# Turning the normalised tokens of a pre-norm attention layer: six of eight token tiles stored and reloaded by transposing loads instead of turned by TensorE

### What does this kernel compute?

```python
def layer(x):                                   # x: 16 x 2048 x 1024
    n = _layernorm(x)
    Q, K, V = n @ wq, n @ wk, n @ wv            # 16 heads of 64
    local = _local_window_attn(Q, K, V)         # window of 256
    GQ = n @ wgq                                # 8 latent heads of 64
    GK, GV = pool(n @ wgk), pool(n @ wgv)       # means over 32 tokens: 64 latents
    rem = softmax(mask(GQ @ GK.T / 8)) @ GV @ r_out_w
    out = sigmoid(Q . gate_local_w) * local + sigmoid(Q . gate_remote_w) * rem
    x = x + out @ w_out
    h = _layernorm(x)
    for blk in range(3):                        # dequantised weights, low-rank addends
        y = gelu(_layernorm(_qlora_linear(h, 2 * blk)))
        h = _qlora_linear(y, 2 * blk + 1) + h
    return x + h
```

### What does the change do?

Blocks 4 to 7 (tile 1) are still turned by TensorE, at steps 0 to 3. Blocks 8 to 31 (tiles 2 to 7) are stored from A_XN to a scratch tensor in HBM at the start of the step after their normalisation, and each is read back by one transposing load, straight into the 4096-column buffer, one step later still (steps p = 1 to 4 of tile j). Both are issued on SyncE's queue. VectorE's next normalisation waits for the store of the block before, its pooling moves a step later and waits for the load, and the keys and values of tiles 2 to 7 wait for the loads. TensorE's `turn` and ScalarE's `turned` are not run for these blocks.

```diff
         def turn_at(g):
             j, p = divmod(g, 8)
-            return 4 * (j + 1) + p if p < 4 and j + 1 < NJ else None
+            return 4 + p if g < 4 else None
+
+        def turned_at(g):
+            j, p = divmod(g, 8)
+            return 4 * (j + 1) + p - 1 if j >= 1 and 1 <= p <= 4 and j + 1 < NJ else None
...
             def project(kind, w, g):
-                if p == 0:
+                if p == 0 and j < 2:
                     ...
+                elif p == 0:
+                    for i in range(4):
+                        t.wait_ge(tr_x[i], 16 * (j - 1))
...
             def norm_l(m):
                 v.wait_ge(rstd1, m + 1)
-                if m >= 5:
+                if 5 <= m <= 8:
                     u = junit["tp", m - 1]
                     v.wait_ge(u.filled, u.nth["tp", m - 1])
+                elif m > 8:
+                    v.wait_ge(st_xn1[(m - 1) % 2], 16 * ((m - 9) // 2 + 1))
...
             def pool_l(m):
                 j, i = divmod(m, 4)
-                u = junit["tp", m]
-                v.wait_ge(u.drained, u.nth["tp", m])
+                if m < 8:
+                    u = junit["tp", m]
+                    v.wait_ge(u.drained, u.nth["tp", m])
+                else:
+                    v.wait_ge(tr_x[i], 16 * (j - 1))
...
                 mask_a(g)
-                if p >= 1 and turn_at(g - 1) is not None:
+                if g >= 1 and turn_at(g - 1) is not None:
                     pool_l(turn_at(g - 1))
+                if turned_at(g - 1) is not None:
+                    pool_l(turned_at(g - 1))
...
+            def store_xn1(m):
+                q.wait_ge(xn_done, m + 1)
+                q.dma_start(xn1_d[m * 128:m * 128 + 128, :], a(A_XN, 1024)).then_inc(st_xn1[m % 2], 16)
+
+            def load_t(m):
+                j, i = divmod(m, 4)
+                q.wait_ge(st_xn1[m % 2], 16 * ((m - 8) // 2 + 1))
+                if i == 0:
+                    u = junit["q", 8 * (j - 2) + 7]
+                    q.wait_ge(u.filled, u.nth["q", 8 * (j - 2) + 7])
+                    q.wait_ge(pooled, 4 * (j - 1))
+                dst = a(axt(j), 4096).rearrange("p (c t) -> p c t", c=8)[:, :, i * 128:i * 128 + 128]
+                q.dma_start_transpose(dst, xn1_d[m * 128:m * 128 + 128, :]).then_inc(tr_x[i], 16)
...
             for s in range(8 * NJ):
                 j, p = divmod(s, 8)
+                if norm_at(s - 1) is not None and norm_at(s - 1) >= 8:
+                    store_xn1(norm_at(s - 1))
                 if resid_at(s - 1) is not None:
                     store_x2(resid_at(s - 1))
...
                 if j >= 1 and p == 3:
                     load_fb(8 * (j - 1) + 7)
+                if turned_at(s) is not None:
+                    load_t(turned_at(s))
```

More of the change, by code:

```diff
@@ L112, in build_program @@
     xn2_d = dscr("xn2", [NTOK, D])
+    xn1_d = dscr("xn1", [NTOK, D])
     w_d = [dscr("w0s", [128, 8192]), dscr("w1s", [128, 8192])]
@@ L196, in build_program @@
         ld_x7 = [sem(f"ld_x7{p}") for p in range(4)]
+        st_xn1 = [sem(f"st_xn1{p}") for p in range(2)]
+        tr_x = [sem(f"tr_x{i}") for i in range(4)]
         st_x2 = [sem(f"st_x2{p}") for p in range(2)]
@@ L343, in values @@
                     t.wait_ge(ld_w[f"wv{hf}"], 16)
-                tp = junit["tp", 4 * j + tc]
-                t.wait_ge(tp.drained, tp.nth["tp", 4 * j + tc])
+                if j < 2:
+                    tp = junit["tp", 4 * j + tc]
+                    t.wait_ge(tp.drained, tp.nth["tp", 4 * j + tc])
+                else:
+                    t.wait_ge(tr_x[tc], 16 * (j - 1))
                 u = junit["v", j, tc, hf] = nextj()
```

### What does the profiler show before the change?

The page is one execution under the profiler, slowest core; times in us unless marked ns, Lnnn a source line. Parts: engine busy times, 40 slices in busy tenths (PEclk is TensorE's granted clock), DMA queues, the critical chain, the costliest instruction groups (busy, mean ns, idle before and its releaser), DMA issues.

```text
span 1566.5 us, 27462 instructions; the slowest of 8 cores (1553.4 to 1566.5 us)
## 1 busy us (share of the span) xinstructions
PE 1451.2 (93%) x9286; PEld 661.2 (42%) x9286; DVE 989.5 (63%) x1589; ACT 804.0 (51%) x1220; POOL 102.4 (7%) x185
## 2 busy tenths in 40 slices
PE   5887997999989999999985899999999999999998
PEld 2333443444434444444432344444444444444443
DVE  3524675665756667665473667767767767667666
ACT  3645554555544655645551345554565655544552
POOL 2100000000000000000010000100010100000000
PEclk9999999999999999999997999999999999999999
DMA  9999556373564745445797225221121211223324
GB/s 141 180 211 149 93 143 133 97 188 73 155 124 111 193 105 148 108 119 159 142 203 111 68 65 132 56 51 35 39 62 40 67 36 34 82 81 121 121 82 148
DMA packets 106134, 172.55 MB, mean 110 GB/s; under 512 B 48000, under 2 KB 65408, under 8 KB 100368
## 3 DMA queue, kind: packets, MB, share of 16 engines
q1 hardware_dynamic: 79008, 108.03, 26.4%
q0 software_dynamic: 26992, 62.78, 21.4%
HBM read 151.13 MB, written 42.47 MB: 124 GB/s over the span
## 4 chain that ended last, share of the span: by engine, by line
PE 70%; DMA 11%; DVE 7%; ACT 4%; issue 3%; DVEq 3%; SPq 2%; ACTq 0%; POOL 0%; another core or an unknown queue 0%; POOLq 0%
PE ps L555 19%; PE ps L583 13%; PE ps L338 8%; PE ps L590 6%; PE ps L522 6%; PE ps L350 4%; DMA AR<-wgqT 3%; DMA AR<-fs 3%; DMA fs<-AR 3%; PE ps L430 3%; PE ps L465 3%; ACT AR L730 2%; PE ps L494 2%; SPq L1390 2%; PE ps L452 2%
## 5 line engine op out<-in xcount | busy, mean ns | idle before, releaser
L555 PE MATMUL ps<-AR 128*128 128x512 bf16 x1536 | 340.2, 381 | 4.6 <-DVE AR L1006 4.3
L797 ACT ACTIVATE AR<-AR,FC 128x512 bf16<-128x512 bf16 x192 | 146.4, 806 | 212.2 <-DVE AR L1077 212.0
L338 PE MATMUL ps<-AR 128*128 128x512 bf16 x1024 | 235.9, 384 | 2.1 <-DMA AR<-wk 2.1
L583 PE MATMUL ps<-AR 128*128 128x512 bf16 x1024 | 232.8, 380 | 2.3 <-DVE AR L991 2.3
L555 PEld LDWEIGHTS ps<-AR 128*128 128x128 bf16 x1536 | 150.4, 98 | 189.1 <-issue 13.1
L730 ACT ACTIVATE AR<-ps 128x1024 bf16<-128x1024 f32 (+2 forms) x192 | 180.7, 977 | 9.7 <-PE ps L465 9.7
L687 ACT ACTIVATE AR<-ps 128x512 bf16<-128x512 f32 x144 | 85.9, 597 | 193.0 <-PE ps L350 87.8
L781 ACT ACTIVATE AR<-ps,CB 128x512 bf16<-128x512 f32 x192 | 124.9, 682 | 105.8 <-PE ps L555 105.6
L1063 DVE TENSOR_TENSOR AR<-AR 128x512 bf16<-128x512 bf16 x192 | 80.8, 425 | 146.0 <-ACT AR L781 143.9
L583 PEld LDWEIGHTS ps<-AR 128*128 128x128 bf16 x1024 | 97.9, 98 | 124.0 <-issue 11.1
L962 DVE TENSOR_TENSOR AR<-AR,CST 128x1536 bf16<-128x1536 bf16 x64 | 61.2, 957 | 140.7 <-ACT AR L730 140.7
(11 more groups left out here) (113 smaller groups left out, 1524.0 us busy)
## 6 DMA issues: line engine op xcount, KB each, us to landing
AR<-wss SPq DMA_DIRECT2D x26, 1024.0 KB, 6.5
AR<-scT POOLq DMA_DIRECT2D x48, 512.0 KB, 7.4
AR<-x_in POOLq DMA_DIRECT2D x64, 256.0 KB, 6.2
AR<-fs SPq DMA_DIRECT2D x128, 128.0 KB, 6.2
y<-AR SPq DMA_DIRECT2D x32, 512.0 KB, 2.9
x<-AR SPq DMA_DIRECT2D x32, 256.0 KB, 6.1
xn<-AR SPq DMA_DIRECT2D x32, 256.0 KB, 3.6
AR<-x SPq DMA_DIRECT2D x32, 256.0 KB, 3.4
```

Source lines behind the costliest of these rows:

```text
L338: mm = t.matmul(u.ap, w(c, p * 128, 128), xt(j, c), start=(c == 0), stop=(c == 7))
L555: mm = t.matmul(u.ap, wmat(2 * k3, c, oc * 128, 128), rt(tt, c), start=(c == 0), stop=(c == 7))
L583: mm = t.matmul(u.ap, wmat(2 * k3 + 1, c, oc * 128, 128), a(yb + c * 512, 512), start=(c == 0), stop=(c == 7))
L797: s.activation(yb, yb, AF.Gelu, bias=LNB[:, 8 * i + c:8 * i + c + 1], scale=LNG[:, 8 * i + c:8 * i + c + 1]).then_inc(g_done)
```

### How fast was the old version?

| what | value |
|---|---|
| three runs | 1573.48, 1646.1, 1780.51 us |
| profiled execution | 1568.13 us, span 1566.5 us (cores 1553.4 to 1566.5 us) |
| TensorE matmul busy | 1451.2 us, 93% |
| VectorE busy | 989.5 us, 63% |
| ScalarE busy | 804.0 us, 51% |
| SyncE's DMA queue | 108.03 MB, 26.4% of 16 engines |
| chain that ended last | PE 70%, DMA 11%, DVE 7%, ACT 4% |

### What was predicted before the run?

TensorE was taken to set the pace, busy 95 of 100 us in the 64 steps. 1568.1 - 14.9 (turning) + 5 (pooling's wait) = 1558 us, plus 2 or 3 us for factor loads: 1561 us, range 1545 to 1635.

### What happened to the run time?

The edit cost 5.0% of the run time.

The changed kernel is slower: the ratio of its times to those of the kernel before is 1.0505, 95% interval 1.039 to 1.0621.

What follows compares the result with a forecast made beforehand.

Steps and rivals of the forecast that it cites:

- Turning 24 blocks takes 14.9 us of TensorE, and these come off the end: TensorE in the 64 steps: 24 turned blocks at 0.62 us each go, shortening the kernel by 14.9 us.
- No projection waits for its transposed block: TensorE's projections: a load lands 5.3 us after issue, its first TensorE reader comes three steps of some 10 us later.
- The pooling waits about 0.6 us, in three of four steps: VectorE's pooling: load lands at 571.2 us, pooling stood at 570.65 us; 18 waits of 0.6 us, 11 us in all.
- Half of that reaches TensorE, 5 us: Of VectorE's 11 us, half reaches TensorE through the mixing that releases the latent output's PSUM bank: 5 us.
- VectorE's waits for ScalarE: Existing waits of VectorE, expected to take up part of the pooling's 11 us.
- Two or three microseconds for factor loads queued behind the new transfers: SyncE's queue: factor loads behind transposing loads add 2 or 3 us, taking 1558 us to 1561 us.
- The way named as strongest to a slower kernel, 1598 us: Crowded queue: loads land after about 11 us, pooling holds VectorE 5 us or more in 18 steps, half passes: 45 us.

### Why was the prediction wrong?

It forecast 1561 us, no change beyond 2 per cent, and gave 18 per cent to a slowdown. The kernel became 5 per cent slower.

The main cause: VectorE's pooling of a block waits for that block's transposing load, which SyncE issues at the end of a step, behind factor loads that themselves wait for VectorE's mixing. Mixing, factor loads, transposing load, pooling and the next mixing became one circle, longer than a step (15.5 us in the one read in the timeline, where the two steps of TensorE ahead of it took 12.6 and 12.3 us), and TensorE waits for the mixing to free a PSUM bank. With the loads issued at the top of the step and nothing else changed, the ratio fell from 1.0505 to 1.0156 (1.0103 to 1.0209). With the pooling's wait taken away and the loads left late it was 1.0147 (1.0093 to 1.02). These two runs show the cause of 3.5 of the 5.05 per cent.

Point by point:

- **Turning 24 blocks takes 14.9 us of TensorE, and these come off the end.** The first half is right: the line's busy time went from 21.4 to 6.5 us. The second is wrong in size. With nothing turned and nothing in its place the kernel took 0.996 of the time before (0.9931 to 0.9988), some 6 us less. As a mean of eight cores TensorE's idle time rose by 4.2 us, with 6.3 us more in front of the latent output, where it waits for the mixing, and its matmul time fell by 8.5 us only. A sign of the first was on the page of the kernel before: the latent output already had 34.0 us of waits for VectorE. Why the matmuls that stayed took 6.4 us longer is open.
- **No projection waits for its transposed block.** Right: in the changed kernel no core's TensorE waits for a transposing load.
- **The pooling waits about 0.6 us, in three of four steps.** This is the step that failed. It rested on a single step in which only two factor loads stand before the transposing load, and on a landing time of 5.3 us measured on the transposing loads ahead of the feed-forward part. It took the end of those loads as a time that stays, although they are held until a mixing is done. In the changed kernel the loads landed 7.6 us after issue at the median and 15.4 us at most, four factor loads stood before two of the four transposing loads of a tile, and the pooling waited 72.5 us in 15 waits, 4.8 us each.
- **Half of that reaches TensorE, 5 us.** Also too small. Over eight cores VectorE's two new waits come to 94.2 us (63.5 for loads, 30.7 for stores) and TensorE's wait for the mixing rose by 75.1 us, four fifths of that, or about seven tenths if the 10.6 us more of VectorE's waiting for the gate factors are counted in. VectorE's waits for ScalarE, which were to take up a part, hardly shrank: the largest went from 140.7 to 135.2 us on the slowest cores. A late pooling makes the mixing late, the mixing makes the next factor loads late, and these the next transposing load: a delay that goes round is not taken up by slack.
- **The clock was in no term.** After 8.33 us without work TensorE ran eight matmuls of 512 columns in 3.41 us, 426 ns each, where the same line takes 1.89 us. The granted clock was 1.00 before this gap, 0.66 in it and 0.52 in the four microseconds behind it, near the lower of the two levels, 1.2 and 2.4 GHz. Over the span it fell from 0.981 to 0.955 on the slowest cores, and matmul busy time rose by 13.9 us with 14.9 us of work gone. The Trainium skill, "TensorE: Matmul & The Clock Gate", section "Wait — 56ns, not 53.3ns?", gives 426.7 and 215.7 ns for 512 columns at the two levels; the trace agrees at the lower one with 426 ns.
- **The normalisation's wait for the store of the block before was not seen.** The stores landed 9.0 us after issue at the median, and the wait came to 34.5 us on the slowest core. Taken away by itself it gave nothing (ratio 1.0516 against 1.0505). With the loads early, taking it away brought 1.0156 (1.0103 to 1.0209) down to 1.0077 (1.005 to 1.0103), intervals that just meet.
- **Two or three microseconds for factor loads queued behind the new transfers.** Too small. With both new waits of VectorE gone the kernel still took 1.0077 (1.005 to 1.0103) where leaving the turning out gave 0.996: about 1.2 per cent, some 18 us. The factor loads landed 7.9 us after issue, 6.2 us before, and VectorE waited 59.7 us for them as a mean of eight cores, 37.5 us before. The Trainium skill, "DMA: Bandwidth & Descriptors", under "Queues, rings and completion order", says that a DMA engine takes the descriptors of one ring in the order in which they stand; all of these transfers are issued by SyncE, and the longer landings fit it, but no run here put the transposing loads on another queue, so queueing is not told apart from the load on the DMA engines themselves.
- **The way named as strongest to a slower kernel, 1598 us.** It named the right wait, a load that lands after the pooling wants it, and nearly its size: 5 us or more in 18 steps, where 4.8 us in 15 waits were measured. Its reason was another one, loads that need 11 us to land. They needed 7.6 us at the median, and with the loads issued at the top of the step they landed no sooner (8.2 us) and the wait was gone: they were issued too late. The 1598 us fell short by the pass-through of one half, the missing clock, the missing store and a gain of 14.9 us that was some 6 us, and the measured median of 1657.8 us lies beyond the range's upper end of 1635 us.

In shares of the time before, from nothing turned to the changed kernel, 0.996 to 1.0505: 3.5 per cent for the pooling's late loads, 0.8 for the store's wait, 1.2 for the rest of the traffic. The three are taken off one after the other in that order, and another order would divide them otherwise: taken off first, the store's wait was worth nothing. The 0.8 is hardly larger than its uncertainty.

### What carries over to other kernels?

When a piece of work moves from TensorE to a queue, ask first which engine waits for the landing and what that engine releases next; here the load's users on TensorE never waited for it, and the one reader on VectorE, a sum of 1.2 us, waited 72.5 us in all. On an engine that issues its transfers in the order of the program, as SyncE does here, a transfer that depends on nothing recent belongs ahead of those that wait for this step's results: the place in the program was worth 3.5 per cent, where the removal of the turning was worth 0.4. And before a buffer's wait is moved, look at who fills the buffer next: normalising in place took one wait away and made a 60.3 us wait for input.

### What did the runs show of the hardware that I had not expected?

A wait of 8.33 us on TensorE cost about 1.7 us more afterwards, as eight matmuls took 3.62 us in the timeline and not 1.89 us, at a granted clock of 0.52. Over the span matmul time was 20.7 us longer, as a mean of eight cores, than with nothing turned (1458.6 against 1437.9 us), more than the 14.9 us of turning that were saved; on the slowest cores 15.7 of 18.9 us stand in the two groups of matmuls at and behind this wait (latent output and latent scores). A transposing load of 128 x 1024 took 1.25 to 5.2 us of SyncE's own time to issue in the changed kernel (median 2.86 us), and 1.27 us at the median when it stood first in its step: behind other transfers its issue itself took longer.
